# DLRM tower on one core: low parts spread over a pair of tables, and tile 3's Gram in one row

## The chip, the cores and the metric

The kernel runs on one core of a Trainium2 chip. The metric is the device time of one launch in microseconds, as the median of the timed runs. The five engines go their own ways and meet at semaphores: TensorE (PE in the rows, its weight loads PEld), VectorE (DVE), ScalarE (ACT), GpSimd (POOL) and SyncE (SP), which only starts transfers here. Every engine works through its own queue strictly in program order; an instruction that waits holds up all behind it.

## The reference

```python
e = stack([tbl_f[ids[:, f]] for f in range(26)], axis=1)      # 512 samples x 26 x 128
combined = concatenate([dense[:, None, :], e], axis=1)          # 512 x 27 x 128
inter = einsum('bnd,bmd->bnm', combined, combined)[:, I, J]     # upper triangle, 351 pairs
h = concatenate([dense, inter, dense], axis=1)                  # 607
h = maximum(h @ W_top1 + b_top1, 0)                             # 512
h = maximum(h @ W_top2 + b_top2, 0)                             # 256
y = h @ W_top3                                                  # 1
```

The tables have 1000 to 125,000 rows of 128 float32.

## The kernel before

The 512 samples are 4 tiles (t = 0 to 3) of 128. All vectors end up transposed in `vecs_t` (128 dimensions on the partitions, then tile, sample and field).

**Hot tables.** Twelve of the smallest tables (1000 rows, padded to 8 chunks of 128, C = 8) are not gathered but multiplied: a one-hot matrix of a chunk (128 rows by 512 samples) picks rows for all four tiles at once. For accuracy the table is cut in two, a high part made by a copy to float32r on ScalarE (`table_hi`, L450) and a low part, table minus high part, made by VectorE (`table_lo`, L344). So a chunk of a table is two matmuls, "hi" (L544) and "lo" (L546), with the same one-hot. Tables 0 and 1 go one by one, then the tables go in pairs p = 1 to 5 (tables 2p and 2p+1); within a pair TensorE alternates: chunk c of 2p (hi, lo), chunk c of 2p+1 (hi, lo), then chunk c+1. VectorE makes the one-hots of a pair for both tables at once (L332, 128x1024) for chunks 0 to 6; ScalarE makes the last (L422 and L431). A low part is made in halves of four chunks, (s, 0) and (s, 1) for table s. In the loop of L332 before the change, low parts stand behind the one-hots of chunks 3, 4, 5 and 6, in the order (2p, 0), (2p+1, 0), (2p, 1), (2p+1, 1). A one-hot of chunk c waits until the pair before has used its chunk c (`hot_used`); a low part (s, 0) waits for `hi_ready` of its table. SyncE loads table s once the low part of table s-5 is done (there are five buffers).

**Cold tables.** The other 14 tables are gathered by GpSimd (L309), one indirect transfer for each table and tile, 56 in all, in order of tile and in groups of 4, 4, 4 and 2 tables. TensorE transposes a group ("turn", L528, 4 or 2 transposes), and ScalarE (L442, groups of tiles 0 and 1) or VectorE (L386, tiles 2 and 3) copies it to `vecs_t`. The turns of tiles 0 and 1 are put into the hot part: behind chunk 3 or 7 of a pair.

**Gram.** `gram_products(t, k)` (L566) computes the 27x27 products of 32 samples of a tile, a "gang", k = 0 to 3: 32 matmuls of float32, which the trace shows as 64, since each takes two passes. Even gangs are copied to `gram_s` by ScalarE (L498), odd ones by VectorE (L395). When all four gangs are copied, SyncE and ScalarE write them to scratch in HBM (L231), and then repack them from there to `pairs` (L253) in the layout that the first layer wants.

**Layers.** `one(t, o)`, o = 0 to 3: first layer of a tile, a matmul with the dense features (L577) and three with the pairs (L593); `two(t, o)`, o = 0, 1: four matmuls (L604); `three(t, 0)`: two (L610). VectorE adds the bias, cuts at zero and stores each result (L380; L376 for the last layer). They use two PSUM banks in turn (`acc`), so a layer waits until the one before the last is stored. For tile 3 the dense matmuls of the first layer are pulled ahead ("dense") into banks of their own.

**The order of the second half** is one list, `work`, that all engines follow: TensorE does a unit, VectorE and ScalarE their copies of it in the same order. It is written out by hand; its lines before the change stand in the diff below.

Of the kernel before, what the change touches and what calls it, by code (L numbers as in the profile page):

```python
# [36 lines left out]
def dlrm_tower(nc, ids, hot_ids, dense, hot_tables, tables, w1_in, w2_in, vec_in, scratch, out):  # L37
# [20 lines left out]
    GANGS = 4  # L58
# [20 lines left out]
    lows = [(s, i) for s in (0, 1) for i in range(PARTS[s])]  # L79
    lows += [(2 * p + s, i) for p in range(1, PAIRS) for i in range(2) for s in (0, 1)]  # L80
    low_at = {u: n + 1 for n, u in enumerate(lows)}

    SPLITS = 4

# [8 lines left out]
    with ExitStack() as ctx:  # L93
# [3 lines left out]
        def ps(name, shape, dt):  # L97
            return ctx.enter_context(nc.psum_tensor(name, shape, dt))
# [27 lines left out]
        gram = [ps(f"gram{i}", [P, 4 * P], F32) for i in range(GANGS)]  # L126
# [37 lines left out]
        def one(t):  # L164
            return [("one", t, o) for o in range(O1)]

        def rest(t):
            return [("two", t, 0), ("two", t, 1), ("three", t, 0)]

        work = []  # L170
        for k in range(GANGS):
            work += [("pick", None, 2 * k), ("pick", None, 2 * k + 1), ("gram", 0, k)]
        for k in range(GANGS):
            work += [("gram", 1, k), ("turn", 2, k)]
        for k in range(GANGS):
            work += [("gram", 2, k), ("one", 0, k)]
        work += [("two", 0, 0), ("two", 0, 1), ("turn", 3, 0), ("three", 0, 0)] + one(1)
        work += [("turn", 3, 1), ("two", 1, 0), ("two", 1, 1), ("one", 2, 0), ("one", 2, 1), ("turn", 3, 2), ("three", 1, 0),
                 ("turn", 3, 3)]
        work += [("gram", 3, 0), ("one", 2, 2), ("gram", 3, 1), ("gram", 3, 2), ("one", 2, 3), ("gram", 3, 3)]  # L180
        work += [("dense", T - 1, o) for o in range(O1)] + rest(2) + one(3) + rest(3)
        layers = [u for u in work if u[0] in ("one", "two", "three")]
        acc_number = {u: n for n, u in enumerate(layers)}
# [131 lines left out]
        def _(dve):  # L315
# [4 lines left out]
            def ids_there(s):  # L320

                if s in (0, *IDS_FIRST):
                    dve.wait_ge(hot_ids_landed[(0, *IDS_FIRST).index(s)], 16)
# [5 lines left out]
            def one_hots_made(p, c):  # L329

                dve.wait_ge(hot_used, max(used_at[2 * p - 2, c, None], used_at[2 * p - 1, c, None]))
                nc.vector.tensor_scalar(one_hot[:, c, :, :], ids_bc[:, 2 * p:2 * p + 2, :], row_of[:, c:c + 1], None,  # L332
                                        ALU.is_equal).then_inc(hot_dve, 1)

            def low_part(s, i):
                if s == 0:
                    dve.wait_ge(hi_ready, i * HALVES // PARTS[0] + 1)
                elif i == 0:
                    dve.wait_ge(hi_ready, s + HALVES)
                    if s >= SPLITS:  # L340

                        dve.wait_ge(hot_used, used_at[s - SPLITS, C - 1, None])
                cs = slice(i * C // PARTS[s], (i + 1) * C // PARTS[s])
                nc.vector.tensor_tensor(table_lo[:, s % SPLITS, cs, :], table[:, s % TABLES, cs, :],  # L344
                                        table_hi[:, s % SPLITS, cs, :], ALU.subtract).then_inc(lo_ready, 1)
# [13 lines left out]
            for p in range(1, PAIRS):  # L359
                ids_there(2 * p)  # L360
                for c in range(C - 1):
                    one_hots_made(p, c)
                    if c >= 3:
                        low_part(2 * p + (c - 3) % 2, (c - 3) // 2)

            dve.wait_ge(w1_landed, 16)
            nc.vector.tensor_tensor(w1[:, 0, :], w1[:, 0, :], w1[:, 1, :], ALU.add).then_inc(w1_ready, 1)
# [328 lines left out]
```

## Time and profile before

| | us |
|---|---|
| median of three timed runs | 120.61 |
| the runs | 118.88, 120.61, 121.64 |
| profiled execution | 118.26 |
| its span, first to last instruction | 116.4 |
| TensorE busy in the span | 104.2 (90%) |
| VectorE / ScalarE / GpSimd busy | 63.5 / 40.1 / 61.8 |
| mean granted TensorE clock | 0.971 |

The profiled execution runs the tables up to about 62.6 us, the Gram of tiles 1 and 2 and tile 0's first layers up to about 83, layers of tile 1 and 2 with tile 3's Gram up to 101, and tile 3's own layers last. Times in the trace count from the start of the span.

### The profile page before, as it was taken

How to read it: one execution, taken by the hardware profiler on the slowest of the kernel's cores; microseconds unless marked ns; L12 is line 12 of the kernel's file. 1: busy time of each engine (PE TensorE's matmuls, PEld its weight loads, DVE VectorE, ACT ScalarE, POOL GpSimd, SP SyncE). 2: the span in 40 equal slices, each digit the busy share in tenths (PEclk: the TensorE clock that was granted, in tenths of full speed). 3: DMA queues.
4: the chain of work that ended last, by engine and by line, in shares of the span. 5: the costliest groups of instructions: out<-in, count | busy, mean ns of one | idle time of the engine just before them, and what ended most of it. 6: DMA issues, size and time to landing. Idle time of an engine off the chain costs nothing.

```text
span 116.4 us, 3492 instructions
## 1 busy us (share of the span) xinstructions
PE 104.2 (90%) x1536; PEld 89.5 (77%) x1536; DVE 63.5 (55%) x121; ACT 40.1 (34%) x63; POOL 61.8 (53%) x63
## 2 busy tenths in 40 slices
PE   5999938999999999999999958799999989981992
PEld 5957716888888888899999846789899878951990
DVE  0299999898899998990010425122545532230232
ACT  5089929716929929846203100100000011000000
POOL 2388987777877768777777777777200000000000
PEclk9999997799999999999999999999999999999599
DMA  2999997844826991121221535642620000053000
GB/s 38 287 371 400 394 394 221 301 162 117 304 77 165 428 350 55 45 51 45 68 51 51 194 76 131 205 108 51 197 65 2 0 6 6 0 158 62 0 0 1
DMA packets 8241, 16.41 MB, mean 141 GB/s; under 512 B 4257, under 2 KB 4513, under 8 KB 7970
## 3 DMA queue, kind: packets, MB, share of 16 engines
q1 hardware_dynamic: 5776, 11.48, 29.2%
q0 software_dynamic: 1792, 3.67, 11.1%
q10 hardware_dynamic: 658, 1.03, 2.8%
q8 instruction: 12, 0.20, 0.7%
q14 instruction: 3, 0.02, 0.1%
HBM read 14.41 MB, written 1.77 MB: 139 GB/s over the span
## 4 chain that ended last, share of the span: by engine, by line
PE 73%; DVE 13%; DMA 8%; issue 2%; ACTq 1%; ACT 1%; SPq 0%
PE gram L566 15%; PE acc L546 9%; PE turned L544 8%; PE acc L544 8%; PE turned L546 8%; PE acc L593 7%; PE acc L604 5%; DMA table<-in_hot 4%; DVE one_hot L326 4%; PE acc L577 3%; DVE table_lo L344 3%; DVE one_hot L332 3%; PE turned L528 3%; PE gram L528 3%; PE turned L593 2%
## 5 line engine op out<-in xcount | busy, mean ns | idle before, releaser
L309 POOL DMA_INDIRECT rows<-in_tbl,ids_i x56 | 61.0, 1089 | 19.8 <-issue 16.8
L332 DVE TENSOR_SCALAR one_hot<-ids_bc,row_of 128x1024 fp32r<-128x1024 int16 x35 | 26.1, 757 | 2.0 <-PE turned L546 1.2
L544 PE MATMUL turned<-one_hot,table_hi 128*128 128x512 f32 (+1 forms) x64 | 23.7, 378 | 0.3 <-ACT table_hi L455 0.3
L546 PE MATMUL turned<-one_hot,table_lo 128*128 128x512 f32 (+1 forms) x64 | 23.0, 367 | 0.0
L566 PE MATMUL gram<-vecs_t 128*27 128x27 f32 x1024 | 18.2, 226 | 3.1 <-issue 1.9
L566 PEld LDWEIGHTS gram<-vecs_t 128*27 128x27 f32 x1024 | 16.1, 150 | 5.7 <-issue 2.9
L546 PE MATMUL acc<-one_hot,table_lo 128*128 128x512 f32 (+1 forms) x48 | 17.6, 380 | 2.3 <-DVE table_lo L344 2.3
L544 PE MATMUL acc<-one_hot,table_hi 128*128 128x512 f32 (+1 forms) x48 | 17.8, 384 | 0.0
L380 DVE TENSOR_SCALAR h<-acc,vec 128x128 f32<-128x128 f32 x20 | 7.0, 351 | 19.1 <-PE acc L593 13.9
L344 DVE TENSOR_TENSOR table_lo<-table,table_hi 128x512 fp32r<-128x512 f32 (+1 forms) x26 | 16.4, 639 | 0.1
L498 ACT ACTIVATE gram_s<-gram 128x216 f32<-128x216 f32 x8 | 2.8, 351 | 39.3 <-PE gram L566 39.3
L544 PEld LDWEIGHTS turned<-one_hot,table_hi 128*128 128x128 f32 x64 | 12.0, 188 | 3.1 <-DVE one_hot L326 0.6
L546 PEld LDWEIGHTS turned<-one_hot,table_lo 128*128 128x128 f32 x64 | 12.1, 189 | 2.1 <-DVE table_lo L344 0.5
L546 PEld LDWEIGHTS acc<-one_hot,table_lo 128*128 128x128 f32 x48 | 9.7, 201 | 4.4 <-DVE table_lo L344 3.2
L450 ACT ACTIVATE table_hi<-table 128x1024 fp32r<-128x1024 f32 x11 | 11.3, 1053 | 2.8 <-DMA table<-in_hot 2.8
L395 DVE COPY gram_s<-gram 128x216 f32<-128x216 f32 x8 | 3.1, 382 | 14.7 <-PE gram L566 14.7
L544 PEld LDWEIGHTS acc<-one_hot,table_hi 128*128 128x128 f32 x48 | 9.7, 201 | 1.3
L593 PE MATMUL acc<-pairs,w 117*128 117x128 f32 x72 | 10.0, 275 | 0.0
L593 PEld LDWEIGHTS acc<-pairs,w 117*128 117x128 f32 x72 | 9.0, 192 | 0.0
L442 ACT ACTIVATE vecs_t<-gram 128x512 f32<-128x512 f32 (+1 forms) x8 | 4.4, 548 | 11.0 <-PE gram L528 11.0
L604 PE MATMUL acc<-h,w 128*128 128x128 f32 x64 | 7.9, 276 | 0.0
L326 DVE TENSOR_SCALAR one_hot<-ids_bc,row_of 128x512 fp32r<-128x512 int16 x14 | 5.9, 477 | 3.5 <-DMA ids_bc<-in_hot_ids 3.5
(41 smaller groups left out, 90.7 us busy)
## 6 DMA issues: line engine op xcount, KB each, us to landing
table<-in_hot SPq DMA_DIRECT2D x11, 512.0 KB, 6.0
w<-in_W_top SPq DMA_DIRECT2D x1, 1280.0 KB, 7.2
ids_bc<-in_hot_ids SPq DMA_DIRECT2D x1, 1024.0 KB, 8.6
rows<-in_tbl,ids_i POOLq DMA_INDIRECT x56, 3.6
scratch<-gram_s SPq DMA_DIRECT2D x8, 108.0 KB, 2.1
scratch<-gram_s ACTq DMA_DIRECT2D x8, 108.0 KB, 2.4
pairs<-scratch SPq DMA_DIRECT2D x4, 156.0 KB
table<-in_hot SPq DMA_DIRECT2D x2, 256.0 KB, 4.5
```

The lines of the kernel that those rows point to most:

```text
L309: pool.indirect_dma_start(rows[:, t % RINGS, COLD.index(f), :], None, tables[f], bass.IndirectOffsetOnAxis(ap=ids_i[:, t, f:f + 1].bitcast ...
L326: nc.vector.tensor_scalar(one_hot[:, c, s % 2, :], ids_bc[:, s, :], row_of[:, c:c + 1], None, ALU.is_equal).then_inc(hot_dve, 1)
L332: nc.vector.tensor_scalar(one_hot[:, c, :, :], ids_bc[:, 2 * p:2 * p + 2, :], row_of[:, c:c + 1], None, ALU.is_equal).then_inc(hot_dve, 1)
L344: nc.vector.tensor_tensor(table_lo[:, s % SPLITS, cs, :], table[:, s % TABLES, cs, :], table_hi[:, s % SPLITS, cs, :], ALU.subtract).then_ ...
L380: last = nc.vector.tensor_scalar(to[:, t % 2, o, :], layer_bank(kind, t, o), vec[:, bias:bias + 1], 0.0, ALU.add, ALU.max)
L450: nc.scalar.activation(table_hi[:, s % SPLITS, :, :], table[:, s % TABLES, :, :], ACT.Copy).then_inc(hi_ready, 1)
L528: last = nc.tensor.transpose(group_bank(t, j)[:, i, :], rows[:, t % RINGS, COLD.index(f), :], ident[:])
L544: nc.tensor.matmul(hot_bank(s, h), table_hi[:, s % SPLITS, c, :], picked, start=(c == 0), stop=False)
L546: nc.tensor.matmul(hot_bank(s, h), table_lo[:, s % SPLITS, c, :], picked, start=False, stop=(c == C - 1)).then_inc(hot_used, 1)
L566: last = nc.tensor.matmul(gram[k][G * s:G * s + N, i * N:i * N + N], one, one, start=True, stop=True)
L593: last = nc.tensor.matmul(bank, w1[0:R, 2 + c, oc], pairs[:, t % 2, :, c * G:c * G + G], start=False, stop=(c == 2))
L604: last = nc.tensor.matmul(bank, w2[:, c, oc], h1[:, t % 2, c, :], start=(c == 0), stop=(c == O1 - 1))
```

## The change

Two places are edited. First, in VectorE's loop over a pair, the four low parts stand behind the one-hots of chunks 0, 1, 3 and 4 instead of 3, 4, 5 and 6; their order among themselves is the same. Second, in `work`: gangs 0 and 1 of tile 2 now follow each other, and tile 0's first layers stand one gang later each. Tile 3's last two turns stand between the two halves of tile 1's second layer; the four gangs of tile 3 follow in one row; and all four units of tile 2's first layer stand behind them, where before two of them stood ahead and two between the gangs.

```diff
+    LOW_BEHIND = (0, 1, 3, 4)
...
-        for k in range(GANGS):
-            work += [("gram", 2, k), ("one", 0, k)]
+        work += [("gram", 2, 0), ("gram", 2, 1), ("one", 0, 0), ("gram", 2, 2), ("one", 0, 1), ("gram", 2, 3), ("one", 0, 2),
+                 ("one", 0, 3)]
         work += [("two", 0, 0), ("two", 0, 1), ("turn", 3, 0), ("three", 0, 0)] + one(1)
-        work += [("turn", 3, 1), ("two", 1, 0), ("two", 1, 1), ("one", 2, 0), ("one", 2, 1), ("turn", 3, 2), ("three", 1, 0),
-                 ("turn", 3, 3)]
-        work += [("gram", 3, 0), ("one", 2, 2), ("gram", 3, 1), ("gram", 3, 2), ("one", 2, 3), ("gram", 3, 3)]
+        work += [("turn", 3, 1), ("two", 1, 0), ("turn", 3, 2), ("turn", 3, 3), ("two", 1, 1)]
+        work += [("three", 1, 0)] + [("gram", 3, k) for k in range(GANGS)] + one(2)
         work += [("dense", T - 1, o) for o in range(O1)] + rest(2) + one(3) + rest(3)
...
                     one_hots_made(p, c)
-                    if c >= 3:
-                        low_part(2 * p + (c - 3) % 2, (c - 3) // 2)
+                    if c in LOW_BEHIND:
+                        n = LOW_BEHIND.index(c)
+                        low_part(2 * p + n % 2, n // 2)
```

Line numbers behind the edits grow by one or two in the changed kernel (L332 becomes L333, L344 L345, L566 L568, L593 L595).

On VectorE, at the first pair (tables 2 and 3), behind the last one-hots of table 1 (L326), before the change:

```order
L326 TENSOR_SCALAR one_hot<-ids_bc,row_of 128x512 x2
L332 TENSOR_SCALAR one_hot<-ids_bc,row_of 128x1024 x4
L344 TENSOR_TENSOR table_lo<-table,table_hi 128x512
L332 TENSOR_SCALAR one_hot<-ids_bc,row_of 128x1024
L344 TENSOR_TENSOR table_lo<-table,table_hi 128x512
L332 TENSOR_SCALAR one_hot<-ids_bc,row_of 128x1024
L344 TENSOR_TENSOR table_lo<-table,table_hi 128x512
```

The same place with the change:

```order
L327 TENSOR_SCALAR one_hot<-ids_bc,row_of 128x512 x2
L333 TENSOR_SCALAR one_hot<-ids_bc,row_of 128x1024
L345 TENSOR_TENSOR table_lo<-table,table_hi 128x512
L333 TENSOR_SCALAR one_hot<-ids_bc,row_of 128x1024
L345 TENSOR_TENSOR table_lo<-table,table_hi 128x512
L333 TENSOR_SCALAR one_hot<-ids_bc,row_of 128x1024 x2
L345 TENSOR_TENSOR table_lo<-table,table_hi 128x512
```

The first low part stands behind one one-hot instead of four, the second behind two instead of five.

On TensorE, from the last turns of tile 3 to its pulled-ahead dense matmuls, before the change:

```order
L528 MATMUL turned1<-ident,rows 128x128 x2
L566 MATMUL gram0<-vecs_t 27x27 x32
L577 MATMUL acc0<-dense_t,w1 128x128
L593 MATMUL acc0<-pairs,w1 128x128 x3
L566 MATMUL gram1<-vecs_t 27x27 x32
L566 MATMUL gram2<-vecs_t 27x27 x32
L577 MATMUL acc1<-dense_t,w1 128x128
L593 MATMUL acc1<-pairs,w1 128x128 x3
L566 MATMUL gram3<-vecs_t 27x27 x32
L577 MATMUL turned0<-dense_t,w1 128x128
```

With the change, from the same turns on:

```order
L530 MATMUL turned1<-ident,rows 128x128 x2
L606 MATMUL acc0<-h1,w2 128x128 x4
L612 MATMUL acc1<-h2,vec 1x128 x2
L568 MATMUL gram0<-vecs_t 27x27 x32
L568 MATMUL gram1<-vecs_t 27x27 x32
L568 MATMUL gram2<-vecs_t 27x27 x32
L568 MATMUL gram3<-vecs_t 27x27 x32
L579 MATMUL acc0<-dense_t,w1 128x128
L595 MATMUL acc0<-pairs,w1 128x128 x3
L579 MATMUL acc1<-dense_t,w1 128x128
```

The two units of the first layer that stood between the gangs, and two more from ahead of the turns, now stand behind the last gang.

## Rows read from the trace of the kernel before

**Rows 1.** Page: granted clock in 40 slices (tenths); instruction queue (transfers, MB, share).
```profile
PEclk9999997799999999999999999999999999999599
...
q8 instruction: 12, 0.20, 0.7%
```
**Rows 2.** Chain of waits, 12 to 24 us (start us, us, what).
```profile
13.30 2.65 DVE one_hot L332 x4
15.95 0.60 DVE table_lo L344
...
17.21 0.61 DVE table_lo L344
```
**Rows 3.** Timeline of TensorE, first pair (start us, us, instruction, [idle before <-releaser]).
```profile
14.45 0.40 PE L544 MATMUL acc<-one_hot,table_hi 128*128 128x512 f32 x1
16.60 0.49 PE L546 MATMUL acc<-one_hot,table_lo 128*128 128x512 f32 x1 [1.75 <-DVE table_lo L344]
...
17.87 0.50 PE L546 MATMUL acc<-one_hot,table_lo 128*128 128x512 f32 x1 [0.53 <-DVE table_lo L344]
...
23.44 0.40 PE L544 MATMUL acc<-one_hot,table_hi 128*128 128x512 f32 x1
23.67 0.39 PE L546 MATMUL acc<-one_hot,table_lo 128*128 128x512 f32 x1
...
26.63 0.60 PE L528 MATMUL gram<-ident,rows 128*128 128x128 f32 x4
```
**Rows 4.** Window: stretch, length, busy PE PEld DVE ACT POOL, granted clock, DMA share, GB/s.
```profile
18.68:22.08 3.40, 3.40 (x10) 2.68 (x8) 3.40 (x6) 3.40 (x8) 2.53 (x3) 0.51 0.69 198
```
**Rows 5.** Timeline of GpSimd's gathers; the gathers' time to landing, whole run.
```profile
11.93 4.14 POOL L309 DMA_INDIRECT rows<-in_tbl,ids_i  x1 [0.30 <-issue]
...
45.12 1.51 POOL L309 DMA_INDIRECT rows<-in_tbl,ids_i  x1 [0.30 <-issue]
...
63.80 0.94 POOL L309 DMA_INDIRECT rows<-in_tbl,ids_i  x1 [0.30 <-issue]
...
81.28 0.94 POOL L309 DMA_INDIRECT rows<-in_tbl,ids_i  x1 [0.30 <-issue]
...
DMA to landing us min/median/max: 2.5/3.6/7.3
```
**Rows 6.** Timeline of TensorE, Gram of tiles 1 and 2.
```profile
69.23 0.31 PE L566 MATMUL gram<-vecs_t 128*27 128x27 f32 x8 [1.30 <-issue]
...
73.54 0.42 PE L566 MATMUL gram<-vecs_t 128*27 128x27 f32 x16 [0.60 <-issue]
```
**Rows 7.** Chain of waits, 90 to 99 us.
```profile
90.47 0.23 PE acc L577 x2
90.69 0.67 PE acc L593 x6
...
92.73 0.69 DVE vecs_t L386
...
97.87 0.74 PE gram L566 x30
```
**Rows 8.** Chain of waits, from the last gang's copy on.
```profile
100.77 0.40 DVE gram_s L395
...
107.26 2.85 PE turned L593 x12
110.11 1.72 PE gram L593 x12
111.83 1.84 PE acc L604 x16
```
**Rows 9.** Timeline of TensorE, 94 to 107 us.
```profile
94.11 1.08 PE L566 MATMUL gram<-vecs_t 128*27 128x27 f32 x64 [0.52 <-DVE vecs_t L386]
...
100.64 0.71 PE L577 MATMUL turned<-dense_t,w 128*128 128x128 f32 x4
...
103.52 0.89 PE L610 MATMUL acc<-h,vec 128*1 128x128 f32 x4
```

## Prediction

> **What bounds the kernel now.** I read four views in this order. First the page: the granted TensorE clock is full in nearly every slice but for two places, slices 7 and 8 (17.5 to 23.3 us) and the slice before the last two [rows 1]. Then the chain of waits: TensorE holds 73% of it, so what counts is where TensorE waits or runs at the low clock. Three such places can be moved by this change.
>
> The first is the first pair of tables, 2 and 3. VectorE makes four one-hots of 1024 columns in a row, 2.65 us, before the first low part at 15.95, then a fifth one-hot, and only at 17.21 the low part of table 3 [rows 2]. On TensorE, the product with the high part goes at 14.45; its partner with the low part starts at 16.60, after 1.75 us of waiting, and the low product of table 3 at 17.87, after 0.53 us more [rows 3]. Then the clock falls to the level of 1.2 GHz for 3.40 us (granted 0.51) [rows 4]. The pair (32 products and 4 transposes, up to the transposes at 26.63) takes 26.63 - 14.45 = 12.18 us. At the full clock one product follows another after 23.67 - 23.44 = 0.23 us [rows 3].
>
> The second is instruction supply in the Gram work. TensorE waits 1.30 us at 69.23 and 0.60 us at 73.54 with nothing as releaser but "issue" [rows 6]. The page has a queue of its own for instructions, 12 transfers, 0.20 MB [rows 1], which is 16.4 KB each; 3072 matmuls and weight loads in 12 transfers are 256 instructions each. Counting instructions in program order, the waits stand 256 apart, so TensorE reached the end of a block before the next was there. From the end of one wait to the end of the next is 73.54 - 69.23 = 4.3 us.
>
> The third is the end. The last gang of tile 3 is done at 100.7; the chain from its copy at 100.77 to the first layer of tile 3 at 107.26 takes 6.49 us (copy, write, repack) [rows 8], and TensorE has work for only 3.8 us of it (100.64 to 104.41) [rows 9]: it waits 2.85 us, and the layers behind take 2.85 + 1.72 = 4.57 us in the chain [rows 8], since the page's slice there has the clock at 5 tenths [rows 1].
>
> **The change, term by term.** All durations are of the profiled execution, 118.26 us with a span of 116.4. The three timed runs are 118.88, 120.61 and 121.64: their median is 2.35 us above it.
>
> *Term 1, low parts.* VectorE's work is the same, in another order: c0, low 2, c1, low 3, c2, c3, low 2, c4, low 3, c5, c6. With 0.66 us for a one-hot (2.65 for four) and 0.60 for a low part [rows 2], from 13.30: c0 is ready at 13.96, the first low part at 14.56, c1 at 15.22, low 3 at 15.82, c2 16.5, c3 17.1, the second low of 2 at 17.7, c4 18.4, the second low of 3 at 19.0, c5 19.7, c6 20.3. TensorE starts the pair at 14.45 as before; its low product of table 2 wants the low part at 14.68 and has it; that of table 3 wants it at 15.14 and gets it at 15.85: a wait of 0.7 us in place of 1.75 and 0.53. From there a chunk (four products) takes 0.91: c1 at 16.1, c2 17.0, c3 17.9, transposes 18.8, c4 19.25, c5 20.2, c6 21.1, c7 22.0, end 22.9, each behind its operands. So the pair ends at 22.9, not 26.63: **-3.7 us**, of which 3.40 x 0.49 = 1.7 are the clock. That the clock stays up I take from TensorE's 1.30 us wait at 69.23, longer than 0.7: the clock did not fall there (slices 22 to 24 have their 9) [rows 1, 6]. If it falls all the same the term is -2.0; if the first gap closes wholly, -4.4.
>
> Does the next pair keep the pace? A pair costs VectorE 7 x 0.66 + 4 x 0.60 = 7.0 us and TensorE 32 x 0.23 = 7.3 plus transposes, so VectorE's lead stays. The new first low part of a pair stands ahead of six one-hots and waits for ScalarE's high part: for pair 4, 5 it wants it at 20.9, and ScalarE's order gives it at about 17.8. Table loads 7 and 8 wait for low parts and go out 1.3 us sooner; nobody waited for them. The gathers on GpSimd are the other supplier: one took 4.14 us instead of 1, just while VectorE made its row of one-hots [rows 5]; with a low part after the first one-hot I expect it shorter by up to 2 us. Even unmoved, the group of tile 2 that is last (its issue at 63.80, 1.25 us steps) lands before its transposes at 71.07 - 3.7 = 67.3, with the median landing of 3.6 us [rows 5]; and the last of all, issued at 81.28, by 84.9.
>
> *Term 2, tile 2's Gram.* Gang 1 now follows gang 0 at once, so the block of 256 instructions after the wait at 73.54 holds one layer less and is used up in about 3.2 us where the next takes 4.3 to come. A gap of about 1.0 us opens; the layer moved past it saves 0.2, since a layer behind layers starts quicker (0.23 and 0.67 us for its two parts [rows 7]) than one behind a gang. I take **+0.7**; bounds 0 and +1.3, the longest issue wait [rows 6]. The copies and tile 2's write come a layer earlier, and no one waits for them.
>
> *Term 3, ahead of tile 3's Gram.* Now the two last transposes are followed by half of tile 1's second layer and by its third, so the copies (0.69 us for the first of them [rows 7]) no longer hold up TensorE; before, it waited 0.52 us ahead of 94.11 [rows 9]. But the third layer now stands right behind the second, and waits for VectorE to keep it, 0.4 us (the two halves of the same pair at 103.52 take 0.89 us [rows 9] where the matmuls alone take 0.5). Net **-0.1**, bounds -0.5 and +0.4.
>
> *Term 4, four gangs in a row.* A gang (64 matmuls, 128 instructions) runs in about 1.05 us [rows 9], so four are 4.2 us, and a block of 256 lasts 2.1 us. Two block ends fall within. The first was fetched long before. For the second, counting from the block end some 0.7 us into the gang at 94.11, the next came at 97.87 [rows 7, 9]: 3.1 us, in a stretch with hardly any other transfer. So TensorE waits 3.1 - 2.1 = 1.0, against 0.14 before: **+0.9**; bounds 0 and 4.3 - 2.1 = +2.2.
>
> The Trainium skill, "Runtime: NRT & Kernel Launch", section "Instruction fetch mechanics", says that instructions come in 16 KiB blocks of 256, and that crossing a block's edge is "mostly hidden". The size agrees with the trace; the cost doesn't, with 1.30 and 0.60 us. By that rule the two terms would be nothing, and the sum 1.6 us lower.
>
> *Term 5, the end.* The first layer of tile 2 (four units) moves behind tile 3's Gram: 4 x 0.90 us [rows 7]. Behind the last gang TensorE now has 3.6 + 3.8 = 7.4 us of work, where write and repack take 6.49. So the repacked pairs are there about 0.9 us before they are wanted: **-2.85 us** of waiting. With no wait ahead of them the 24 matmuls of tile 3's first layer run at 0.11 us (0.67 for six [rows 7]), 2.7 us instead of 4.57: **-1.9**. What follows from 111.83 on is unchanged. The repack needs only tile 1's first layer done, and queues on SyncE and ScalarE hold nothing else by then.
> The layers behind gangs become one fewer once more: -0.2.
>
> Sum: -3.7 + 0.7 - 0.1 + 0.9 - 2.85 - 1.9 - 0.2 = **-7.15 us**, so 111.1 in the terms of the profiled execution. Carried to the median it would be 120.61 - 7.15 = 113.5. Part of the spread of the runs may well be the clock after waits which now go, so I set 112.0, between the two.
>
> **Rivals.** (a) Instruction blocks cost nothing (rule above): 112.0 - 1.6 = 110.4. The wait rows speak against it, but the gaps depend on other transfers. (b) The clock falls in the first pair all the same, or elsewhere: 112.0 + 1.7 = 113.7. (c) Instruction supply is worse: each block in a row of gangs 4.3 us, so terms 2 and 4 are +1.3 and +2.2, together 1.9 more: 113.9. (d) TensorE, 3.7 us ahead, runs into the gathers: tile 1's last gather is issued at 45.12 and its group wanted about 49.2 (52.92 before the change); with the longest landing, 7.3 us [rows 5], it comes at 52.4: 3.2 given back, 115.2. Against it: such a landing is seen only in the crowded start. (e) The end is covered only in part, because the write and repack take longer beside tile 2's layers or TensorE starts them late; half of term 5 is lost: 114.4. (f) The other side: the low part at a pair's head waits for ScalarE's high part, which stands behind a copy that waits for TensorE's transposes, and the one-hots queue behind it. Per pair that closes a ring. It costs nothing while the high parts come less than about 3 us later than wanted; past that each of the five pairs pays. At 2.2 us a pair, 11 us, it is 111.1 + 11 = 122.1. The 3 us of room at pair 4, 5 speak against it.
>
> **How the numbers follow.** Forecast 0.50; (a) 0.12; (b) 0.12; (c) 0.10; (d) 0.07; (e) 0.04; (f) 0.05. The low end takes (a) and the upper bound of term 1 together, 112.0 - 1.6 - 0.7 = 109.7, set at 109.5; the high end reaches over (b), (c), (e) and (d) with half a microsecond for the median's spread, 116.0. (f) lies outside. A measurement of this kernel tells about 2% from no change, that is 118.2 and 123.0. All but (f) lie under 118.2, so faster 0.93; (f) splits into 0.04 within and 0.03 slower.
>
> **What would show it.** Pair 2, 3 right: wait for low parts on TensorE near 0.7 us in all, clock full from 17 to 23 us, the pair's last transposes near 22.9. Terms 2 and 4: "issue" waits of about 1 us ahead of Gram matmuls of tiles 2 and 3. Term 5: no wait for pairs ahead of tile 3's first layer, its 24 matmuls in 2.7 us. It is wrong if TensorE waits for gathered rows, for high parts by way of VectorE, or if the clock falls in a new place.

## The result and the profile after

The change made the kernel faster: 111.75 us against 119.75 us as medians of four runs each (before: 118.88 to 121.64, one more run than in the table ahead of the prediction; now: 110.3 to 112.24). The ratio is 0.928, 95% interval 0.906 to 0.950. In a second group of runs (B below) it was 111.01 against 118.62, ratio 0.945 (0.934 to 0.955). The ratios compare the fast executions of each kernel alone, leaving out those over 1.5% above its fastest, so they are not quite the quotients of the medians. The prediction was 112.0 (109.5 to 116.0). The profiled execution took 111.98 us with a span of 110.2, where before it was 118.26 and 116.4.

The page of the changed kernel, its share of engines and its granted clock in 40 slices:

```profile
span 110.2 us, 3492 instructions
...
PE 99.9 (91%) x1536; PEld 86.4 (78%) x1536; DVE 62.7 (57%) x121; ACT 40.2 (36%) x63; POOL 58.0 (53%) x63
...
PEclk9999999999999999999999999999999999999999
```

Both low stretches of [rows 1] are gone. TensorE's timeline of the changed kernel, in the order of the five terms (start, length, instruction, idle before it and its releaser):

```profile
15.00 0.40 PE L546 MATMUL acc<-one_hot,table_hi 128*128 128x512 f32 x1
...
16.43 0.50 PE L548 MATMUL acc<-one_hot,table_lo 128*128 128x512 f32 x1 [0.53 <-DVE table_lo L345]
...
23.65 0.60 PE L530 MATMUL gram<-ident,rows 128*128 128x128 f32 x4
...
65.94 0.31 PE L568 MATMUL gram<-vecs_t 128*27 128x27 f32 x8 [0.99 <-issue]
...
70.85 1.51 PE L568 MATMUL gram<-vecs_t 128*27 128x27 f32 x80 [1.23 <-issue]
...
74.85 0.54 PE L568 MATMUL gram<-vecs_t 128*27 128x27 f32 x24 [0.71 <-issue]
...
89.50 2.80 PE L568 MATMUL gram<-vecs_t 128*27 128x27 f32 x182
93.36 1.28 PE L568 MATMUL gram<-vecs_t 128*27 128x27 f32 x74 [1.06 <-issue]
94.58 0.49 PE L579 MATMUL acc<-dense_t,w 128*128 128x128 f32 x2
...
102.61 1.60 PE L595 MATMUL turned<-pairs,w 117*128 117x128 f32 x12 [0.69 <-DMA pairs<-scratch]
104.05 1.50 PE L595 MATMUL gram<-pairs,w 117*128 117x128 f32 x12
105.39 1.99 PE L606 MATMUL acc<-h,w 128*128 128x128 f32 x16
```

Against [rows 3] the waits of 1.75 and 0.53 us in the first pair are one of 0.53. Against [rows 6] there are now four issue waits of 0.7 us or more instead of one (0.99, 1.23, 0.71, 1.06; before 1.30, 0.60 and a few tenths). And the wait for pairs ahead of tile 3's first layer is 0.69 us, where before the change it was 2.85:

```profile
107.26 2.85 PE L593 MATMUL turned<-pairs,w 117*128 117x128 f32 x12 [2.85 <-DMA pairs<-scratch]
```

(The 2.85 in front is the length of the twelve matmuls at the low clock, which [rows 8] show too; the wait is the one in brackets.)

The chain of waits at the end, to be held against [rows 8]:

```profile
94.68 0.39 DVE gram_s L397
...
95.53 2.49 DMA scratch<-gram_s
...
98.72 3.85 DMA pairs<-scratch
...
102.61 1.60 PE turned L595 x12
```

The repack takes 3.85 us in this execution, against 2.42 in the one before the change:

```profile
104.80 2.42 DMA pairs<-scratch
```

So it still ends last, though TensorE had work for most of the time.

### The profile page after: what moved, and what is told of

Read it like the earlier page. It is cut to its first block, busy times and chain, and to the rows that moved or that the text cites. A ratio compares the mean times of both kernels' runs of the same rounds, so it can differ in the third digit from the quotient of the medians.

```text
span 110.2 us, 3492 instructions
## 1 busy us (share of the span) xinstructions
PE 99.9 (91%) x1536; PEld 86.4 (78%) x1536; DVE 62.7 (57%) x121; ACT 40.2 (36%) x63; POOL 58.0 (53%) x63
## 4 chain that ended last, share of the span: by engine, by line
PE 71%; DVE 11%; DMA 10%; issue 4%; ACTq 1%; ACT 1%; SPq 0%
PE gram L568 16%; PE turned L546 9%; PE acc L548 8%; PE turned L548 8%; PE acc L546 8%; PE acc L606 5%; PE acc L595 5%; DMA table<-in_hot 4%; DVE one_hot L327 4%; DMA pairs<-scratch 3%; DVE table_lo L345 3%; PE turned L530 3%; PE gram L530 3%; PE acc L579 2%; DMA scratch<-gram_s 2%
## 5 line engine op out<-in xcount | busy, mean ns | idle before, releaser
L310 POOL DMA_INDIRECT rows<-in_tbl,ids_i x56 | 57.2, 1022 | 20.0 <-issue 16.8
L333 DVE TENSOR_SCALAR one_hot<-ids_bc,row_of 128x1024 fp32r<-128x1024 int16 x35 | 25.5, 761 | 0.0
L568 PE MATMUL gram<-vecs_t 128*27 128x27 f32 x1024 | 17.9, 228 | 4.5 <-issue 4.0
L568 PEld LDWEIGHTS gram<-vecs_t 128*27 128x27 f32 x1024 | 16.0, 149 | 6.5 <-issue 4.9
L548 PE MATMUL acc<-one_hot,table_lo 128*128 128x512 f32 (+1 forms) x48 | 16.6, 358 | 0.5 <-DVE table_lo L345 0.5
L546 PE MATMUL acc<-one_hot,table_hi 128*128 128x512 f32 (+1 forms) x48 | 16.9, 364 | 0.0
L345 DVE TENSOR_TENSOR table_lo<-table,table_hi 128x512 fp32r<-128x512 f32 (+1 forms) x26 | 16.3, 636 | 0.1
L548 PEld LDWEIGHTS acc<-one_hot,table_lo 128*128 128x128 f32 x48 | 9.1, 189 | 2.3 <-DVE table_lo L345 1.2
L595 PE MATMUL acc<-pairs,w 117*128 117x128 f32 x72 | 10.0, 275 | 0.0
L546 PEld LDWEIGHTS acc<-one_hot,table_hi 128*128 128x128 f32 x48 | 9.1, 189 | 1.1
L595 PEld LDWEIGHTS acc<-pairs,w 117*128 117x128 f32 x72 | 9.0, 191 | 0.0
L606 PEld LDWEIGHTS acc<-h,w 128*128 128x128 f32 x64 | 7.6, 192 | 0.0
```

What stands on the lines that cost most here:

```text
L310: pool.indirect_dma_start(rows[:, t % RINGS, COLD.index(f), :], None, tables[f], bass.IndirectOffsetOnAxis(ap=ids_i[:, t, f:f + 1].bitcast ...
L546: nc.tensor.matmul(hot_bank(s, h), table_hi[:, s % SPLITS, c, :], picked, start=(c == 0), stop=False)
L548: nc.tensor.matmul(hot_bank(s, h), table_lo[:, s % SPLITS, c, :], picked, start=False, stop=(c == C - 1)).then_inc(hot_used, 1)
L568: last = nc.tensor.matmul(gram[k][G * s:G * s + N, i * N:i * N + N], one, one, start=True, stop=True)
L595: last = nc.tensor.matmul(bank, w1[0:R, 2 + c, oc], pairs[:, t % 2, :, c * G:c * G + G], start=False, stop=(c == 2))
L606: last = nc.tensor.matmul(bank, w2[:, c, oc], h1[:, t % 2, c, :], start=(c == 0), stop=(c == O1 - 1))
```

## The experiments

Where two kernels are compared closely they ran in one group, on one chip. Groups: A with the first four runs below (before: median 118.21 of seven), B with the next three and the last one, "Together" (before: 118.62), C with the two ahead of it (before: 119.46). Each kernel tried has four or five executions.

**The low parts alone.** The order of the second half is put back.

```diff
-        work += [("gram", 2, 0), ("gram", 2, 1), ("one", 0, 0), ("gram", 2, 2), ("one", 0, 1), ("gram", 2, 3), ("one", 0, 2),
-                 ("one", 0, 3)]
+        for k in range(GANGS):
+            work += [("gram", 2, k), ("one", 0, k)]
...
-        work += [("three", 1, 0)] + [("gram", 3, k) for k in range(GANGS)] + one(2)
+        work += [("gram", 3, 0), ("one", 2, 2), ("gram", 3, 1), ("gram", 3, 2), ("one", 2, 3), ("gram", 3, 3)]
```

> Only the low parts are moved; the order of the second half is that of the kernel before. My theory: the first pair's last transposes come 3.7 us earlier than before relative to its start, the clock stays full there, and no later place takes it back, so the profiled span is 116.4 - 3.7 = 112.7 us (time about 114.5), with the wait for pairs ahead of tile 3's first layer (about 2.9 us) and the low clock behind it still there. Rival (the gain of the first pair is given back later to gathers, high parts or instruction supply, and the change lives from its second half): the span is 115 us or more, and a new wait of 1 us or more stands on TensorE between 23 and 73 us.

Measured: 115.37 us (114.5 to 117.06), 2.8 us less than before. On TensorE:

```profile
16.21 0.50 PE L549 MATMUL acc<-one_hot,table_lo 128*128 128x512 f32 x1 [0.53 <-DVE table_lo L346]
...
66.85 0.31 PE L569 MATMUL gram<-vecs_t 128*27 128x27 f32 x8 [1.84 <-issue]
...
105.29 2.93 PE L596 MATMUL turned<-pairs,w 117*128 117x128 f32 x12 [3.52 <-DMA pairs<-scratch]
```

The first pair is repaired (one wait of 0.53) and the end is as bad as before: a wait of 3.52 us, and then the low clock, in this window of the same kernel (length, busy PE, PEld, DVE, ACT, POOL, granted clock, DMA share, GB/s):

```profile
105.20:110.40 5.20, 5.11 (x24) 5.11 (x25) 1.05 (x3) 0.00 (x0) 0.00 (x0) 0.51 0.00 0
```

My theory holds in where the gain is. The spans of the four were 115.2, 112.7, 112.9 and 114.2 us, where I wrote 112.7. The profiled one is the longest: its first issue wait is 0.5 us longer than before, the wait for pairs 0.7, and tile 3's first layer, all of it at the low clock, takes 0.75 us more. An issue wait over 1 us is there, but it is not new (1.30 in [rows 6]). The rival's wait for gathers or high parts is not.

**The order alone.** The low parts are put back.

```diff
-                    if c in LOW_BEHIND:
-                        n = LOW_BEHIND.index(c)
-                        low_part(2 * p + n % 2, n // 2)
+                    if c >= 3:
+                        low_part(2 * p + (c - 3) % 2, (c - 3) // 2)
```

> Only the order of the second half is changed; low parts are as before. My theory: the first pair has its waits of 1.75 and 0.53 us and its low clock as before; the second half gains 3.4 us (wait and clock at the end -4.75, instruction supply +1.6, small ones -0.3), so a span near 113 us, time about 115. The two parts add: both savings together make the 7.2 us of the sum. Rival (the clock fall in the first pair comes by chance and not from the waits): in this kernel the clock stays full between 17 and 23 us although the waits are there.

Measured: 113.88 us (112.93 to 115.8), 4.3 less than before. The first pair of its TensorE, and the window behind its waits:

```profile
16.97 0.50 PE L547 MATMUL acc<-one_hot,table_lo 128*128 128x512 f32 x1 [1.79 <-DVE table_lo L345]
...
18.23 0.50 PE L547 MATMUL acc<-one_hot,table_lo 128*128 128x512 f32 x1 [0.53 <-DVE table_lo L345]
```

```profile
18.80:22.20 3.40, 3.40 (x9) 2.64 (x8) 3.40 (x7) 3.40 (x8) 2.49 (x4) 0.50 0.79 230
```

Waits and low clock stand together as before. But not in every execution: the mean granted clock of its four runs was 1.000, 1.000, 0.985 and 0.985. One fall over 3.4 us costs 3.4 x 0.5 / 115 = 0.015 of the mean, so two runs had one fall and two had none, with the same code. The waits for low parts were seen in the profiled run alone; they follow from VectorE's order, so I take them to be there in all four. Both profiled executions with a wait of 1.75 us or more in the first pair have the fall behind it, and of the profiles without that wait none has a fall there. That is between my theory and the rival: the fall goes with the waits, and it comes in part of the executions. That the waits bring it rests on this pairing, two profiles with them and ten without.

The two halves, 2.8 and 4.3 us, sum to 7.2; both together gave 7.6 in group B (118.62 to 111.01). Within the spread of the runs they add.

**Tile 2 put back.**

```diff
-        work += [("gram", 2, 0), ("gram", 2, 1), ("one", 0, 0), ("gram", 2, 2), ("one", 0, 1), ("gram", 2, 3), ("one", 0, 2),
-                 ("one", 0, 3)]
+        for k in range(GANGS):
+            work += [("gram", 2, k), ("one", 0, k)]
```

> The changed kernel with tile 2's gangs and tile 0's first layers one by one again as before (gram 2,0, one 0,0, gram 2,1, ...). My theory (instructions come in blocks of 256 and a block takes about 4.3 us): the wait for issue of 0.71 us at 74.85 shrinks to 0.1 or less, and the unit ahead of tile 3's first turn starts 0.5 to 0.7 us sooner; the time is 0.5 to 0.7 us less than the changed kernel's. Rival (the wait for issue is a random delay that is not bound to how fast instructions are used up): the sum of issue waits on TensorE stays at 4.0 us within 0.3.

Measured: 110.24 us (109.59 to 111.51) in group A; the changed kernel was in group B, where the kernel before was 0.4 us slower, and had 111.01. Less that 0.4, a gain of about 0.4 us is left, but it is a comparison across chips and no larger than the spread of the runs. The profile is clearer. Tile 2's gangs in this kernel:

```profile
70.94 0.42 PE L568 MATMUL gram<-vecs_t 128*27 128x27 f32 x16 [0.60 <-issue]
...
72.38 1.46 PE L568 MATMUL gram<-vecs_t 128*27 128x27 f32 x64
...
74.86 1.13 PE L568 MATMUL gram<-vecs_t 128*27 128x27 f32 x64
```

The wait of 0.71 us inside the third gang (74.86) is gone. The second gang (72.38) takes 1.46 us instead of 1.1, with a delay of some 0.3 us at its end; no block edge stands there, and where it comes from is open. Issue waits on TensorE sum to 3.1 us, not 4.0. That sum alone would say little, since in other executions it is 3.5 to 4.8 with the new order. But the wait in tile 2's third gang is 0.60 to 1.26 us in all eight executions with the new order of tile 2, and at most 0.35 in all four with the old one (this one, the kernel before, the low parts alone, and the last kernel below): the rival is out. From the start of tile 2's first gang to the second layer of tile 0 it takes 79.03 - 69.47 = 9.56 us, in the changed kernel 79.34 - 68.77 = 10.57.

**A layer between gangs.**

```diff
-        work += [("three", 1, 0)] + [("gram", 3, k) for k in range(GANGS)] + one(2)
+        work += [("three", 1, 0)] + [("gram", 3, 0), ("gram", 3, 1), ("one", 2, 0), ("gram", 3, 2), ("gram", 3, 3)] + one(2)[1:]
```

> The changed kernel with one unit of tile 2's first layer between gangs 1 and 2 of tile 3. My theory: the issue wait of 1.06 us in tile 3's row of gangs goes, the layer of 1.1 us takes its place, and the last gang of tile 3 ends within 0.2 us of where it ends in the changed kernel. The end then hangs on write and repack, not on TensorE: the wait ahead of tile 3's first layer grows from 0.69 to about 1.7 us and the time is the same within 0.3 us. Rival (the issue wait is not filled by other work): the last gang ends 1.1 us later and the time is 1 us longer.

Measured: 110.1 us (109.76 to 111.28). The row of gangs, then the repack in its chain:

```profile
93.95 1.39 PE L568 MATMUL gram<-vecs_t 128*27 128x27 f32 x82 [0.22 <-issue]
...
101.92 1.60 PE L595 MATMUL turned<-pairs,w 117*128 117x128 f32 x12 [0.20 <-DMA pairs<-scratch]
```

```profile
99.40 2.48 DMA pairs<-scratch
```

The issue wait went from 1.06 to 0.22 with a layer of 1.1 us in the gap. From the first gang to the end of the last it is 95.34 - 89.84 = 5.5 us, against 5.1: 0.4 us more, twice what I allowed, but not the 1.1 us of the rival. The layer is one that would otherwise stand behind the gangs, where it takes 0.9 us, so the end of TensorE's work comes about 0.5 us sooner. The wait for pairs did not grow, since the repack happened to take 2.48 us here and not 3.85; so the part of the expectation on the end was not put to a test.

**The changed kernel again**, as the mark for group B.

> The changed kernel once more, as the mark for the other three of this group. All theories: about 7 us faster than the kernel before; from the two halves measured apart (115.37 and 113.88 against 118.21, that is 2.8 and 4.3 us) the sum would be 7.2 us, 111.0 against 118.2.

Measured: 111.01 us (110.41 to 111.31), ratio 0.945. In this execution the clock fell behind an issue wait. Two timeline rows and two windows of it:

```profile
66.50 0.31 PE L568 MATMUL gram<-vecs_t 128*27 128x27 f32 x8 [1.70 <-issue]
...
69.59 2.04 PE L568 MATMUL gram<-vecs_t 128*27 128x27 f32 x128 [0.52 <-DVE vecs_t L388]
```

```profile
64.90:66.50 1.60, 0.00 (x0) 0.00 (x1) 0.00 (x0) 0.00 (x0) 1.29 (x2) 1.00 0.57 138
...
68.50:70.00 1.50, 0.98 (x32) 0.58 (x34) 0.79 (x2) 0.00 (x0) 1.08 (x2) 0.50 0.39 86
```

The wait was 1.70 us where the profiles of the changed kernel and of the kernel before have 0.99 and 1.30, and the clock was at its lower level behind it. It does not come each time: the low parts alone and the layer between gangs had issue waits of 1.84 and 1.83 us at the same place, and the kernel with low parts at chunks 2, 3, 5, 6 (below) one of 2.09, and their clock stayed full behind it. The rows of the last one:

```profile
67.76 0.31 PE L568 MATMUL gram<-vecs_t 128*27 128x27 f32 x8 [2.09 <-issue]
```

```profile
69.00:71.00 2.00, 1.18 (x61) 0.88 (x55) 1.10 (x3) 0.00 (x0) 1.39 (x3) 1.00 0.47 117
```

And this fall cost little. From the first to the second of the rows above it is 69.59 - 66.50 = 3.09 us, against 68.77 - 65.94 = 2.83 in the first profile of the changed kernel, at full clock; the 128 Gram matmuls behind take 16 ns each, as at full clock. So it cost about 0.3 us here, where the fall over the wide products of the first pair cost 1.7.

**Low parts one chunk later.** A dose between 0.5 and 2.3 us of waiting.

```diff
-    LOW_BEHIND = (0, 1, 3, 4)
+    LOW_BEHIND = (1, 2, 4, 5)
```

> The changed kernel with the low parts behind the one-hots of chunks 1, 2, 4 and 5, one place later each. My theory (TensorE's waits in the first pair make the clock fall, and the longer they are the surer): the waits grow from 0.53 us to about 1.3 us in two pieces (0.5 and 0.8). The waiting alone costs 0.6 to 0.8 us against the changed kernel; if the clock falls as well, which I think less likely than not at this size, it is 2.3 us more. Rival (the fall in the kernel before had to do with the place in the program, not with waiting): no fall and no more than 0.8 us.

Measured: 112.4 us (111.24 to 113.72), mean clock 1.00 in all four runs. Its first pair:

```profile
15.42 0.50 PE L548 MATMUL acc<-one_hot,table_lo 128*128 128x512 f32 x1 [0.46 <-DVE table_lo L345]
16.69 0.50 PE L548 MATMUL acc<-one_hot,table_lo 128*128 128x512 f32 x1 [0.53 <-DVE table_lo L345]
```

Two waits, 1.0 us in all, and no fall. That fits my theory and the rival alike, so it does not decide between them. The pair takes 23.90 - 14.57 = 9.33 us against 8.64 for the changed kernel in the same group: 0.7 us. The medians differ by 1.4, but the runs of each lie 0.9 and 2.5 us apart, so I lay no weight on the rest.

**Block edges shifted.** Eight more matmuls and weight loads in the warm-up.

```diff
-    WARM = 12
+    WARM = 16
-    nc.tensor.matmul(acc[0][:, 0:P], ident[:], ident[:], start=True, stop=True)
+    nc.tensor.matmul(acc[0][:, 0:P // 2], ident[:], ident[:, 0:P // 2], start=True, stop=True)
```

> The changed kernel with the warm-up at the start cut in 16 matmuls of 64 columns in place of 12 of 128: 8 more matmuls and 8 more weight loads ahead of everything, nothing else. My theory (waits for issue stand at the edges of blocks of 256 instructions): every issue wait in the Gram work comes 8 matmuls sooner: the one after 56 matmuls of a gang of tile 1 after 48, the one after 182 of tile 3's row after 174; sizes and time as in the changed kernel within 0.5 us. Rival (the waits belong to places of the program, such as a gang's bank or a copy): they stay after 56 and 182.

Measured: 113.38 us (112.04 to 113.61). TensorE in tile 1's and tile 3's Gram:

```profile
66.49 0.87 PE L568 MATMUL gram<-vecs_t 128*27 128x27 f32 x48
68.52 0.42 PE L568 MATMUL gram<-vecs_t 128*27 128x27 f32 x16 [1.16 <-issue]
...
91.86 2.70 PE L568 MATMUL gram<-vecs_t 128*27 128x27 f32 x174
95.58 1.40 PE L568 MATMUL gram<-vecs_t 128*27 128x27 f32 x82 [1.02 <-issue]
```

After 48 and after 174 matmuls, where the changed kernel has 56 and 182: the waits moved by just the eight that were put in at the start of the program, 65 us earlier. They belong to block edges. The time was missed by 2.4 us. Most of that stands in the same kernel's first products:

```profile
1.45 7.09 PE L618 MATMUL acc<-ident 128*128 128x64 f32 x32 [1.45 <-POOL ident L301]
...
10.15 0.63 PE L546 MATMUL turned<-one_hot,table_hi 128*128 128x512 f32 x1
10.58 0.63 PE L548 MATMUL turned<-one_hot,table_lo 128*128 128x512 f32 x1
```

The warm-up took 7.09 us where the changed kernel's took 5.04 in that group, and the products behind it still came 0.43 us apart, the pace of 1.2 GHz, until 13.5 us. TensorE reached the first pair at 18.08, by when VectorE had everything ready: no wait, and a pair of 25.82 - 18.08 = 7.74 us. That is the length of the pair with no stall at all. The pair's last transposes still come 25.82 - 23.28 = 2.5 us later than in the changed kernel's run of this group.

**The first pair alone.**

```diff
-                    if c in LOW_BEHIND:
-                        n = LOW_BEHIND.index(c)
+                    behind = LOW_BEHIND if p == 1 else (3, 4, 5, 6)
+                    if c in behind:
+                        n = behind.index(c)
                         low_part(2 * p + n % 2, n // 2)
```

> The changed kernel with the new places of the low parts in the first pair (tables 2 and 3) alone; pairs 2 to 5 have them behind chunks 3 to 6 as before. My theory (only in the first pair does TensorE wait for low parts; later VectorE is ahead): the first pair is that of the changed kernel (8.6 us from its first product to its last transposes, one wait of 0.5 us), no wait for low parts or one-hots of more than 0.1 us follows in pairs 2 to 5, and the time is that of the changed kernel within 0.5 us. Rival (TensorE, now 3.5 us earlier, needs the new places in the later pairs too): TensorE waits for low parts in pair 2 (tables 4 and 5), where VectorE would give the low part of table 5 at about 25.9 and TensorE wants it at about 24.3: 1.5 us or more of waiting and as much more time.

Measured: 112.47 us (111.75 to 112.65). In pair 2 TensorE has a wait that the changed kernel does not have:

```profile
25.23 0.50 PE L549 MATMUL turned<-one_hot,table_lo 128*128 128x512 f32 x1 [0.53 <-DVE table_lo L345]
```

The pair takes 31.94 - 23.24 = 8.70 us, against 31.03 - 23.28 = 7.75 in the changed kernel. So the new places are needed in the second pair too, and my theory was wrong in that; the rival's 1.5 us were too much, 0.5 is waited. In pairs 3 to 5 nothing is waited for. The changed kernel did not run in this group, so the times are no closer measure.

**Low parts at chunks 2, 3, 5, 6.**

```diff
-    LOW_BEHIND = (0, 1, 3, 4)
+    LOW_BEHIND = (2, 3, 5, 6)
```

> The changed kernel with the low parts behind the one-hots of chunks 2, 3, 5 and 6 in all pairs, one place before where they stood in the kernel before the change. The first pair's waits should be about 1.1 and 0.5 us, its length with the clock up about 10.0 us against 8.65 (0, 1, 3, 4), 9.3 (1, 2, 4, 5) and, before the change, 12.2 with the clock down. My theory (a longer wait makes a fall of the clock more frequent, not certain): the time is 1.3 us more than the changed kernel's where the clock stays up and 3 us more where it falls, with the mean clock at 0.985 in some of the runs. Rival (the clock falls only where TensorE waits 1.75 us at one place): the mean clock is 1.00 in every run that has it there in the changed kernel.

Measured: 113.44 us (113.35 to 115.03), 1.0 more than the kernel above in the same group. Waits of 1.11 and 0.59 us, a first pair of 24.43 - 14.43 = 10.0 us with the clock up. The mean clock of the four runs was 0.999, 0.999, 0.985 and 0.969. Falls come in some runs here, but the changed kernel has one in 3 of its 8 runs as well (0.984, 0.983, 0.984; the one that was profiled came behind an issue wait), and I have no profile of a run here that had one. So this run does not tell where its falls stood, and doesn't decide. The execution with most time at the lower clock (0.969) was the quickest of the four, 113.35 us, so there it cost nothing that the time shows.

**Together.** What the runs point to.

```diff
-        work += [("gram", 2, 0), ("gram", 2, 1), ("one", 0, 0), ("gram", 2, 2), ("one", 0, 1), ("gram", 2, 3), ("one", 0, 2),
-                 ("one", 0, 3)]
-        work += [("two", 0, 0), ("two", 0, 1), ("turn", 3, 0), ("three", 0, 0)] + one(1)
-        work += [("turn", 3, 1), ("two", 1, 0), ("turn", 3, 2), ("turn", 3, 3), ("two", 1, 1)]
-        work += [("three", 1, 0)] + [("gram", 3, k) for k in range(GANGS)] + one(2)
-        work += [("dense", T - 1, o) for o in range(O1)] + rest(2) + one(3) + rest(3)
+        for k in range(GANGS):
+            work += [("gram", 2, k), ("one", 0, k)]
+        work += [("two", 0, 0), ("two", 0, 1), ("turn", 3, 0), ("three", 0, 0)]
+        work += [("one", 1, 0), ("turn", 3, 1), ("one", 1, 1), ("turn", 3, 2), ("one", 1, 2), ("turn", 3, 3), ("one", 1, 3)]
+        work += [("gram", 3, 0), ("gram", 3, 1), ("two", 1, 0), ("gram", 3, 2), ("gram", 3, 3), ("two", 1, 1), ("one", 2, 0),
+                 ("three", 1, 0), ("one", 2, 1), ("one", 2, 2), ("one", 2, 3), ("two", 2, 0), ("two", 2, 1)]
+        work += [("dense", T - 1, o) for o in range(O1)] + [("three", 2, 0)] + one(3) + rest(3)
```

> What the runs point to, put together on the changed kernel: tile 2's gangs and tile 0's layers one by one as before the change; tile 3's turns between tile 1's first layers; tile 3's Gram ahead of tile 1's second layer, with one half of that layer between its gangs 1 and 2; third layers each behind other work, so that TensorE does not wait for VectorE to keep the second. My theory (from tile 3's Gram on, the end hangs on the later of TensorE's work and write and repack, and both come sooner): the waits of 0.69 us for pairs, 0.4 us twice for kept results, 0.7 us and 0.8 us for issue go, 2 to 3 us in all against the changed kernel, about 108.5 where that has 111. Rival (gathers or repack come too late for the earlier Gram): a wait of more than 1 us for gathered rows ahead of tile 3's turns, or for pairs ahead of its first layer, and a time within 0.5 us of the changed kernel.

Measured: 108.89 us (108.55 to 110.11) where the changed kernel had 111.01 (110.41 to 111.31) in the same group; ratio to before 0.926 (0.917 to 0.936). TensorE in its second half:

```profile
86.89 1.97 PE L569 MATMUL gram<-vecs_t 128*27 128x27 f32 x128
88.80 1.16 PE L607 MATMUL acc<-h,w 128*128 128x128 f32 x8
89.89 2.26 PE L569 MATMUL gram<-vecs_t 128*27 128x27 f32 x128
...
100.71 1.60 PE L596 MATMUL turned<-pairs,w 117*128 117x128 f32 x12
```

No wait stands ahead of any of these rows: neither for issue in tile 3's Gram, nor for pairs. (The second row of 128 takes 0.3 us longer than the first.) Tile 3's first layer starts 0.9 us sooner than in the changed kernel's run of this group (100.71 against 101.59), and the start of that execution was the later one (first pair's last transposes at 23.61 against 23.28). It beats both kernels. Four edits were made at once, so what each of them gives is not shown.

## Why the prediction was right, point by point

The difference of the two profiled spans, 110.2 - 116.4 = -6.2 us, cut at the same instructions in both timelines:

| term | predicted | measured | how |
|---|---|---|---|
| start of the first pair | 0 | +0.55 | 15.00 against 14.45 |
| 1, first pair | -3.7 | -3.5 | 23.65 - 15.00 against 12.18 |
| pairs 2 to 5, tile 0 and 1's Gram | 0 | -0.3 | issue wait 0.99 for 1.30 |
| 2, tile 2's Gram, tile 0's layers | +0.7 | +1.1 | 79.34 - 68.77 against 81.52 - 72.03 |
| 3, ahead of tile 3's Gram | -0.1 | -0.7 | 89.50 - 85.91 against 94.11 - 88.08 less two layers, 1.78 |
| 4, tile 3's gangs | +0.9 | +0.7 | 94.58 - 89.50 against 1.00 + 2.33 + 1.02 |
| 5, cover at the end | -3.05 | -2.55 | 102.61 - 94.58 against 6.62 + four layers, 3.96 |
| 5, clock at the end | -1.9 | -1.6 | 105.39 - 102.61 against 111.67 - 107.26 |
| from there on | 0 | +0.1 | |
| sum | -7.15 | -6.2 | |

- **Term 1** came as worked out: one wait of 0.53 and the clock up. The running list of VectorE's and TensorE's times gave 0.7 for the wait. The start, 0.55 us later, is not the change's: the first table's load takes 4.91 us here and 4.37 there. Its clock part, 1.7 us, was treated as certain; the order-alone runs show that even the old waits bring the fall in only part of the executions (two of four there), so on a mean the term is between 1.9 and 3.5.
- **The pace of the later pairs** was argued from sums per pair (7.0 against 7.3 us). That was right for the changed kernel, with no wait in pairs 2 to 5. The first-pair run shows that the sum alone would not have told: with the same work per pair and the old places, pair 2 waits 0.53 us.
- **Gathers.** No wait for gathered rows appears in any run. One sum for them was a tenth short: 63.80 + 3.6 is 67.4, not before 67.3; it did no harm, since that gather was issued 3.6 us earlier (60.19). That the long gather of [rows 5] comes from VectorE's row of one-hots was wrong: the order-alone kernel makes the same row, and its gathers there take 1.5 and 1.1 us; in none of the other eleven profiles does a gather between 9 and 24 us take more than 2.2. Why one took 4.14 in the kernel before is open. GpSimd's timeline and VectorE's row in that kernel:

```profile
12.30 1.48 POOL L310 DMA_INDIRECT rows<-in_tbl,ids_i  x1 [0.30 <-issue]
14.09 1.06 POOL L310 DMA_INDIRECT rows<-in_tbl,ids_i  x1 [0.30 <-issue]
```

```profile
13.58 2.74 DVE L333 TENSOR_SCALAR one_hot<-ids_bc,row_of 128x1024 fp32r<-128x1024 int16 x4
```

- **Terms 2 and 4**, instruction supply, are the best tested: edges at the predicted places, moved by eight with eight more matmuls, filled by a layer at 0.4 us. Of term 2's +1.1 only about 0.5 is the predicted gap (0.71 us inside the third gang, where the kernel before lost about 0.25 at the same edge) and 0.6 is chance: the wait at the edge before it, inside gang 0, was 1.23 us instead of 0.60, though the order up to there is the same, and it is 0 to 1.2 in the other profiles. Term 4's wait was put at 1.0 us and is 1.06, and 1.02 to 1.39 in the seven other profiles with the same row of gangs. The Trainium skill ("Runtime: NRT & Kernel Launch", section "Instruction fetch mechanics") has the block size right, but "mostly hidden" does not hold here: issue waits ahead of Gram matmuls sum to 1.9 us (the kernel before) to 4.8 us (chunks 2, 3, 5, 6) in the profiles.
- **Term 3** gained 0.7 where 0.1 was written. The wait of 0.52 us for copies went, as said. But the two last turns, now in one row, take 0.65 us instead of 0.53 and 0.44, which the term left out, and the third layer behind the second costs 0.1 us more than before, not 0.4.
- **Term 5** was right in direction, and its size was off by half a microsecond: "the repacked pairs are there about 0.9 us before they are wanted" failed. TensorE was ready 0.69 us before them. The step that failed took the repack's 2.42 us of one execution for fixed. That is the shortest of all the profiles whose chain shows it: in the nine others it took 2.48 to 3.85 us. TensorE had the same kind of layers beside it where it took 3.85 and where it took 2.48 (layer between gangs), and stood idle where it took 3.10 (low parts alone), so the layers beside it do not explain the length; what does is open. The wait of 0.69 us did not bring the clock down, so the clock part came in full: the 24 matmuls took 2.78 us (2.7 written), and the kernel before needs 4.41 for them in the timeline, not the 4.57 of the chain.
- **The median.** The sum of -7.15 stands against -8.0 in the first comparison and -7.6 in the second. I set the forecast between two readings because of the spread before. All 21 timed runs of the kernel before in groups A to C have a mean clock of 0.985 or lower, most 0.971 or 0.957, that is low clock for one to four times 3.4 us; the eight runs of the changed kernel have none or one. The three runs at 0.985 took 116.9 us on average, the ten at 0.971 118.5, and the six at 0.957 119.9, so about 1.5 us for each. The falls were a large part of the spread, as supposed. What a fall costs depends on where it comes, though: the three runs of the changed kernel with one took 111.6 us on average, the five without 111.0. That 112.0 came so near the 111.75 is partly luck: the sum of the terms was off by 0.9 us, and the point between the two readings was not worked out.
- **The chances** do not add up in one place: (f) has 0.05, but 0.04 and 0.03 of it are shared out.

## What to carry to other kernels

Work out, in a list of times for both engines, when each operand of the first items of a loop is ready: the sums per round say nothing of the first round, and an idle of 2 us there can cost nearly as much again in clock (here 1.7 us), in the executions in which the clock falls. Order the last stage by what its write-and-read-back needs: put the producer as early as its inputs allow, and independent work behind it. Where small matmuls run in rows, count instructions: put slower work between them. Here one layer near the edge of a block of 256 took the wait there from 1.06 to 0.22 us.

## What the runs showed of the hardware that was not expected

- Issue waits moved by exactly the eight matmuls added 65 us earlier. An issue wait of 1.70 us was followed by the lower clock; issue waits of 1.83, 1.84 and 2.09 us were not.
- The same program (the order alone) had the clock fall in two of four executions.
- A fall over wide products (512 columns) cost 1.7 us, one over Gram matmuls (27 columns) about 0.3.
- In the first microseconds the granted clock in the page reads full while products come 0.43 us apart, the pace of the lower level (behind the short-column warm-up). There the spacing of matmuls tells the clock, not the record. A window of the shifted kernel, clock third from the end, over products that come 0.43 us apart:

```profile
9.00:11.00 2.00, 2.00 (x6) 1.52 (x5) 2.00 (x6) 1.97 (x4) 1.70 (x2) 1.00 1.04 406
```

- The warm-up with more and shorter matmuls (32 passes of 64 columns instead of 24 of 128) took 2 us longer in the one profile of it, and the clock was low for 5 us more behind it. Number and width changed together, so which of them does it is not shown.
